# Residual convolution block and codebook search: a search step in another order of maxima, index minima and one-hot, with filler products on TensorE

## What was changed

The order of VectorE's list within a step changes: the index minima of step j-1 stand behind the maximum of tile 0, the one-hot behind the maximum of tile 2, the search of group 0 ahead of the maximum of tile 6. The values that are searched for are listed in another order (`NEEDLES`), so that the minima for the looked-up tiles and for the third tiles need one reduction each: three per step in place of four. Step 13 is searched as a group like those before it. Steps 12 to 14 get a reduction of their own for the third tile of group 0, as step 15 had. TensorE spreads the indices behind tile 2 and looks up behind tile 5; three filler products per step (8 at the start) write to the bank of the spread indices, and nothing reads them. ScalarE's list follows: the spread copy stands behind mark 0, and the two operations of `high` are apart. In the last step the one-hot of step 14 stands behind the search of group 0. GpSimd gathers the third tile of group 0 first in all steps but the last.

```diff
--- before.py
+++ after.py
@@ -177,8 +177,13 @@
 TRIPLE = 3
 LOOKED_UP = 2
 GROUPS = ((0, 1, 2), (3, 4, 5), (6, 7))
-WEIGHTS = ((0, 1, 2), (0, 1, 2), (1, 2))
-DIRECT_STEPS = (JN - 3, JN - 2, JN - 1)
+WEIGHTS = ((0, 1, 2), (0, 1, 2), (0, 1))
+DIRECT_STEPS = (JN - 2, JN - 1)
+
+
+NEEDLES = (6, 2, 0, 4, 5, 1, 3, 100)
+
+THIRD_ALONE = tuple(range(JN - 4, JN))
 IDX_SLOTS = 4
 OUTS = 3
 SCORE_BANKS = 5
@@ -476,6 +481,7 @@
         s_whi = sem("s_whi")
         s_wlo = sem("s_wlo")
         s_mark = sem("s_mark")
+        s_min_last = sem("s_min_last")
         s_hfl = sem("s_hfl")
         s_hfe = [sem(f"s_hfe{m}") for m in range(3)]
         s_ident = sem("s_ident")
@@ -989,6 +995,14 @@
                                          start=(k == members[0]), stop=(k == members[-1]))
                 t.then_inc(s_group, 1)
 
+            def fill(j, times):
+
+
+                wait(pe, s_away, j)
+                for _ in range(times):
+                    nc.tensor.matmul(spreads[0:PARTS * CH, 0:KBLOCKS * PARTS * CH], cparts[:, 0, :],
+                                     cparts[:, :, :].rearrange("p b c -> p (b c)"), start=True, stop=True)
+
             def spread_indices(j):
 
                 pe.wait_ge(s_min, j + 1)
@@ -1121,34 +1135,35 @@
             combine(vsum[1][:, :], 0, 1, s_dev[1], s_var[1])
             pe.wait_ge(s_free, len(GROUP))
             pe.wait_ge(s_kcode, 2)
+            fill(0, 8)
             tile(0, 0)
             tile(0, 1)
             for j in range(JN - 1):
                 tile(j, 2)
                 if j and j - 1 not in DIRECT_STEPS:
                     add_marks(j - 1, 2)
+                if j:
+                    spread_indices(j - 1)
                 tile(j, 3)
                 image_turn(j)
                 tile(j, 4)
                 tile(j, 5)
                 if j:
-                    spread_indices(j - 1)
+                    fill(j, 1)
+                    lookup(j - 1)
                 add_marks(j, 0)
                 tile(j, 6)
+                fill(j, 2)
                 tile(j, 7)
                 add_marks(j, 1)
                 if j < JN - 2:
                     tile(j + 1, 0)
                     tile(j + 1, 1)
-                if j:
-                    lookup(j - 1)
             tile(JN - 1, 6)
             tile(JN - 1, 7)
+            spread_indices(JN - 2)
             image_turn(JN - 1)
-            for k in range(TRIPLE):
-                tile(JN - 1, k)
-            spread_indices(JN - 2)
-            for k in range(TRIPLE, 6):
+            for k in range(6):
                 tile(JN - 1, k)
             add_marks(JN - 1, 0)
             add_marks(JN - 1, 1)
@@ -1218,7 +1233,7 @@
                 act.wait_ge(s_yc, 1)
                 nc.scalar.copy(yh[:, 0].rearrange("p w n -> p (w n)"), yc[:, 0]).then_inc(s_yh, 1)
 
-            def high(r):
+            def centre(r):
 
                 steps = steps_of(r)
                 act.wait_ge(s_band, half_of(steps[-1]) + 1)
@@ -1231,6 +1246,9 @@
                 nc.scalar.activation(pair_c[r % 2][:, 0:len(steps)],
                                      bands[:, :, steps[0]:steps[-1] + 1].rearrange("p w j e i -> p j w (e i)"),
                                      ACT.Identity, bias=nmean2[:, :]).then_inc(s_yc, 1)
+
+            def rounded_pair(r):
+
                 act.wait_ge(s_yc, r + 1)
                 nc.scalar.copy(whole(pair_h, r), whole(pair_c, r)).then_inc(s_yh, 1)
 
@@ -1373,31 +1391,35 @@
                                 low_square()
             first_high()
             stack_high()
-            high(1)
+            centre(1)
+            rounded_pair(1)
             stack_low()
             act.wait_ge(s_yl, 2)
             for g in FIRST_PAIR_BY_ACT:
                 stack_part(act, 1, 1, g, pair_l)
-            for j in range(JN):
-                if j == JN - 1:
-                    image_copy(j)
+            for j in range(JN - 1):
                 mark_maximum(j, 0)
-                mark_maximum(j, 1)
-                if j < JN - 1:
-                    image_copy(j)
-                mark_maximum(j, 2)
-                mark_maximum(j, 3)
                 if j:
                     spread_copy(j - 1)
-                mark_maximum(j, 4)
-                mark_maximum(j, 5)
+                mark_maximum(j, 1)
+                image_copy(j)
+                mark_maximum(j, 2)
                 if j % 2 == 0 and j + 3 < JN:
-                    high(j // 2 + 2)
+                    centre(j // 2 + 2)
+                for k in range(3, 6):
+                    mark_maximum(j, k)
+                if j % 2 == 0 and j + 3 < JN:
+                    rounded_pair(j // 2 + 2)
                 if j not in DIRECT_STEPS:
                     mark_maximum(j, 6)
                     mark_maximum(j, 7)
                 if j:
                     looked_copy(j - 1)
+            spread_copy(JN - 2)
+            image_copy(JN - 1)
+            for k in range(6):
+                mark_maximum(JN - 1, k)
+            looked_copy(JN - 2)
             spread_copy(JN - 1)
             image_copy(JN)
             looked_copy(JN - 1)
@@ -1638,31 +1660,37 @@
                 nc.vector.max_index(direct[:, j % IDX_SLOTS, k - 6, :], top8[:, k, :], work_of(j, k))\
                     .then_inc(s_find, 1)
 
-            def first_of_group(j):
-
-                dve.wait_ge(s_find, searched(j, "group 1" if j in DIRECT_STEPS else "group 2"))
+            def indices(j, group, pattern):
+
+                base = found[:, j % 2, group]
+                return bass.AP(tensor=base.tensor, offset=base.offset + pattern[0], ap=[list(base.ap[0]), *pattern[1]])
+
+            def first_of_groups(j):
+
+                dve.wait_ge(s_find, searched(j, "group 1"))
                 wait(dve, s_bcast, j - 1)
                 if j % 2 == 0 and j >= IDX_SLOTS:
                     dve.wait_ge(s_gather[(j // 2 - 2) % OUTS], gathered(j // 2 - 2))
-                at = found[:, j % 2]
-                pair = at[:, 0:LOOKED_UP]
-                to = icast[:, j % 2, :].rearrange("p (g n) -> p n g", n=2)
-                nc.vector.tensor_reduce(to[:, 0], pair[:, :, 0:8:2], mybir.AxisListType.X, ALU.min)
-                nc.vector.tensor_reduce(to[:, 1], pair.rearrange("p g (a b) -> p g a b", b=4)[:, :, :, 0:2],
-                                        mybir.AxisListType.XY, ALU.min)
-                if j not in DIRECT_STEPS:
-                    nc.vector.tensor_reduce(third[:, j % IDX_SLOTS, 3:4],
-                                            at[:, 2].rearrange("p (a b) -> p a b", b=4)[:, :, 0:2],
-                                            mybir.AxisListType.XY, ALU.min)
-                groups = slice(1, 2) if j == JN - 1 else slice(0, groups_of(j))
-                nc.vector.tensor_reduce(third[:, j % IDX_SLOTS, groups], at[:, groups, 0:4], mybir.AxisListType.X,
-                                        ALU.min).then_inc(s_min, 1)
+                nc.vector.tensor_reduce(icast[:, j % 2, :].rearrange("p (g n) -> p g n", n=2),
+                                        indices(j, 0, (0, [[8, 2], [2, 2], [1, 4]])), mybir.AxisListType.X, ALU.min)
+                first = int(j in THIRD_ALONE)
+                nc.vector.tensor_reduce(third[:, j % IDX_SLOTS, first:2],
+                                        indices(j, first, (1, [[8, 2 - first], [4, 2], [1, 2]])),
+                                        mybir.AxisListType.XY, ALU.min).then_inc(s_min, 1)
+
+            def first_of_last_group(j):
+
+                dve.wait_ge(s_find, searched(j, "group 2"))
+                nc.vector.tensor_reduce(third[:, j % IDX_SLOTS, 2:4], indices(j, 2, (0, [[2, 2], [1, 4]])),
+                                        mybir.AxisListType.X, ALU.min).then_inc(s_min_last, 1)
 
             def third_of_first_group(j):
 
                 dve.wait_ge(s_find, searched(j, "group 0"))
-                nc.vector.tensor_reduce(third[:, j % IDX_SLOTS, 0:1], found[:, j % 2, 0:1, 0:4], mybir.AxisListType.X,
-                                        ALU.min).then_inc(s_third, 1)
+                if j % 2 == 0 and j >= IDX_SLOTS:
+                    dve.wait_ge(s_gather[(j // 2 - 2) % OUTS], gathered(j // 2 - 2))
+                nc.vector.tensor_reduce(third[:, j % IDX_SLOTS, 0:1], indices(j, 0, (1, [[4, 2], [1, 2]])),
+                                        mybir.AxisListType.XY, ALU.min).then_inc(s_third, 1)
 
             def low(r):
 
@@ -1761,42 +1789,44 @@
             dve.wait_ge(s_kcode, 2)
             for j in range(JN - 1):
                 maximum(j, 0)
-                if j and j - 1 in DIRECT_STEPS:
-                    first_of_group(j - 1)
+                if j:
+                    first_of_groups(j - 1)
                 maximum(j, 1)
                 if j and j - 1 not in DIRECT_STEPS:
                     find_group(j - 1, 2)
                 maximum(j, 2)
                 if j and j - 1 not in DIRECT_STEPS:
-                    first_of_group(j - 1)
```

(53 more changed lines are left out.)

## What the kernel has to compute

```python
def _L1_conv_ref(x, codebook):          # codebook (512, 32)
    xf = x.reshape(b * h * w, d)
    dists = sum(xf ** 2) - 2.0 * (xf @ codebook.T) + sum(codebook ** 2)
    idx = jnp.argmin(dists, axis=1)     # the first of equal ones
    return codebook[idx].reshape(b, h, w, d)

x = x + _L0_conv_ref(_gn(x), ...)       # the convolution block
x = x + _L1_conv_ref(_gn(x), codebook)  # the search
```

## The kernel as it stood

| | |
|---|---|
| time, median of 3 runs | 353.63 us (352.99 to 354.74) |
| the profiled execution: time, span of its slowest core (6) | 355.7 us, 353.7 us |
| spans of the 8 cores in it | 348.3 to 353.7 us |
| mean granted TensorE clock of the cores | 0.929 to 0.957 of full speed |
| busy time, core 6: PE, DVE, ACT, POOL | 300.3, 259.2, 169.6, 124.4 us |
| share of the chain that ended last: PE, DVE, ACT | 48%, 36%, 6% |
| costliest line of PE on that chain (L1087, convolutions) | 36% |
| costliest lines of DVE on it (L1627 maxima, L1632 searches) | 16%, 8% |

### Its profile

One profiled execution on the slowest core, in us unless ns is written; L12 is line 12 of the kernel. 1 busy time (PEld: TensorE's weight loads), 2 busy tenths in 40 slices (PEclk: granted clock), 3 DMA queues, 4 the chain that ended last, 5 costly groups with the idle time before them and its releaser, 6 DMA issues.

```text
span 353.7 us, 4315 instructions; the slowest of 8 cores (348.3 to 353.7 us)
## 1 busy us (share of the span) xinstructions
PE 300.3 (85%) x1274; PEld 203.2 (57%) x1282; DVE 259.2 (73%) x603; ACT 169.6 (48%) x299; POOL 124.4 (35%) x153
## 2 busy tenths in 40 slices
PE   6989999999999999999986588686777777677772
PEld 3987777777777777777765334343333333334421
DVE  4678234553157357888658789999999999999881
ACT  2662011620033013335421767868787878784351
POOL 1542300000020000000000447666667676778682
PEclk9999999999999999999999558989999999998666
DMA  6603996333101112311520232343444334423141
GB/s 114 220 25 98 230 237 146 95 74 104 45 17 52 47 44 62 96 44 44 139 63 0 67 87 47 49 74 56 75 70 71 73 63 79 63 45 52 9 40 33
DMA packets 31367, 26.96 MB, mean 76 GB/s; under 512 B 16112, under 2 KB 27632, under 8 KB 31344
## 3 DMA queue, kind: packets, MB, share of 16 engines
q1 hardware_dynamic: 21600, 24.66, 26.9%
q0 software_dynamic: 9216, 1.05, 6.8%
q10 hardware_dynamic: 528, 0.98, 1.2%
HBM read 11.02 MB, written 2.10 MB: 37 GB/s over the span
## 4 chain that ended last, share of the span: by engine, by line
PE 48%; DVE 36%; ACT 6%; issue 5%; DMA 2%; another core or an unknown queue 1%; SPq 1%; ACTq 0%; POOL 0%; DVEq 0%; POOLq 0%
PE ring L1087 36%; DVE top L1627 16%; DVE found L1632 8%; DVE landing L1683 4%; PE score L1087 4%; PE score L988 2%; PE score L903 2%; PE ring L1007 2%; ACT landing L1323 2%; DMA sidep<-hfp 1%; DMA landing<-in_x 1%; ACT hfp L1240 1%; DVE landing L1537 1%; DVE yl L1675 1%; DVE direct L1638 1%
## 5 line engine op out<-in xcount | busy, mean ns | idle before, releaser
L1813 POOL DMA_INDIRECT outc<-in_codebook,third x42 | 65.1, 1550 | 27.9 <-DVE third L1658 17.8
L1323 ACT ACTIVATE landing<-score,top 128x512 bf16<-128x512 f32 x97 | 64.8, 691 | 18.4 <-DVE top L1627 16.9
L1087 PE MATMUL ring<-hfp,wring 128*128 128x512 f32 x288 | 70.2, 403 | 0.5 <-ACT hfp L1340 0.5
L1627 DVE MAX8 top<-score 128x8 f32<-128x512 f32 x102 | 66.7, 679 | 2.0 <-PE score L980 1.9
L1087 PEld LDWEIGHTS ring<-hfp,wring 128*128 128x128 f32 x288 | 54.1, 188 | 15.9 <-issue 1.2
L1463 DVE CAST wring<-outc 128x384 fp32r<-128x384 f32 (+2 forms) x40 | 14.1, 352 | 43.9 <-DMA outc<-in_weights 24.0
L1188 ACT ACTIVATE landing<-ring,prm 128x512 f32<-128x512 f32 x18 | 12.3, 688 | 70.2 <-PE ring L1087 69.4
L980 PE MATMUL score<-cst,yst 98*128 98x512 f32 x57 | 30.4, 572 | 12.4 <-ACT landing L1323 5.1
L988 PE MATMUL score<-landing,weighted 128*128 128x512 bf16 x91 | 30.9, 445 | 5.4 <-ACT landing L1323 3.4
L1087 PE MATMUL ring<-map,wring 128*128 128x512 f32 x116 | 31.6, 401 | 0.1
L980 PE MATMUL score<-cst,hfp 98*128 98x512 f32 x45 | 23.2, 534 | 7.5 <-ACT landing L1323 4.4
(11 more groups left out here) (192 smaller groups left out, 466.6 us busy)
## 6 DMA issues: line engine op xcount, KB each, us to landing
outc<-in_weights SPq DMA_DIRECT2D x34, 192.0 KB, 2.5
hfp<-hfp SPq DMA_DIRECT2D x12, 255.0 KB, 6.0
yst<-hfp SPq DMA_DIRECT2D x46, 64.0 KB
sidep<-hfp SPq DMA_DIRECT2D x18, 127.5 KB, 2.9
landing<-in_x SPq DMA_DIRECT2D x8, 256.0 KB, 7.3
hfp<-yh SPq DMA_DIRECT2D x24, 64.0 KB
out<-outc SPq DMA_DIRECT2D x5, 256.0 KB
hfp<-yl SPq DMA_DIRECT2D x12, 64.0 KB
```

Source lines behind the costliest of these rows:

```text
L1087: t = nc.tensor.matmul(sums[GBANK[key]][:, 0:width, :], wring[rows, p % NR, PLACE[tap, int(term == WLOW)], :], src[rows], start=(i == firs ...
L1323: nc.scalar.activation(mark_of(k), work_of(j, k), ACT.Sign, bias=top8[:, k, 0:1], scale=-1.0).then_inc(s_mark_max, 1)
L1627: nc.vector.max(top8[:, k, :], work_of(j, k)).then_inc(s_top, 1)
L1813: nc.gpsimd.indirect_dma_start(outb[j // 2 % OUTS][:, w * CH:(w + 1) * CH], None, codebook[:, :], bass.IndirectOffsetOnAxis(at, 0), comput ...
```

## Forecast, written ahead of the run

VectorE was taken as the limit of the search's steady steps. Reductions and step 13 together (-1.3 us), the clock at the start (-0.8 us) and the end (-0.3 us) summed to -2.4 us: 351.2 us, range 348.8 to 353.7 us.

## Measured

The kernel now needs 1.6% less time.

The changed kernel takes 348.56 us (median of 6 runs, 348.11 to 358.23), the kernel before 354.0 us in the runs beside it. The ratio is 0.984, 95% interval 0.982 to 0.987: 5.6 us less (4.7 to 6.3), where 2.4 us less was forecast. The one run at 358.23 us is left out of the ratio, since one die ran disturbed in it.

A forecast was written before the change was run, and what follows sets the result against it.

The forecast's parts named there:

- VectorE as the limit of the steady steps: Steady steps of the search: VectorE busy for all 70.00 of 70 us, so only work taken off VectorE saves time.
- The saving per step: VectorE's list in the search: one reduction fewer, about 0.065 us, in about 12 steps, -0.8 us.
- The waits of VectorE on some cores: Start of the search: VectorE idle 2.4 of 19 us; fillers bring the full clock forward, -0.8 us.
- Step 13 as a group: Step 13: one search less, about 0.67 us; extra reductions of steps 12 to 14 give back 0.2 us.
- The end: End of the kernel: GpSimd one gather behind; earlier gather in step 14 and reordered tail may be worth -0.3 us.
- The strongest way to the other side: Index minimum to lookup exceeds its room: VectorE waits 0.4 us in 13 steps, +5.2 us, 356.4 us; slower had chance 0.11.

## Afterwards

### Why the prediction had the direction right and the size wrong

Faster was forecast, by 2.4 us to 351.2 us, and 348.56 us was measured, below the range that began at 348.8 us. The main cause of the outcome lies in the steady steps, where VectorE sets the time: steps 1 to 11 lost 2.80 us of the 5.36 us that the span lost in the mean of the cores. About 2.1 us of it is VectorE's own work, done in less time (1.3 us in the one-hot's comparisons, 0.8 us in one reduction fewer), and 0.7 us is waits that went. The next are the end (1.35 us) and steps 13 and 14 (1.16 us). The split is read from the traces; of its parts only the meeting with the gathers, the fillers and step 13 as a group were tried by runs.

**VectorE as the limit of the steady steps: right.** On the slowest core it was busy for 70.00 of 70 us before and 69.97 us after. Fillers alone, added to the kernel before, gave the full clock and left the steps at 8.85 and 8.25 us.

**The saving per step: the step that failed.** It was priced as one reduction fewer, 0.065 us, 0.8 us in all, and that term measured 0.07 us per step, 0.77 us in steps 1 to 11. But the durations of the other instructions were taken as fixed when their order changed. The four comparisons of the one-hot took 1.185 us per step before (1.149 us on the odd cores) and 1.047 us after. That is 0.12 us per step, 1.32 us in 11 steps, more than the reduction. The cause is GpSimd: the second comparison met a certain moment of a gather in every step and took 0.41 us instead of 0.26 us. With the gathers of eight steps left out of the kernel before, it took 0.26 us and the steps fell by 0.11 to 0.15 us; with the one-hot of the kernel before moved one maximum later and the gathers running they fell by 0.07 to 0.09 us. In the new order the comparisons of steps 2 to 12 start 0.97 us or more behind a gather's start and take 0.26 us each. The Trainium skill, SBUF — State Buffer, "Who interferes with whom", says that a tensor_scalar in a two-port mode and GpSimd share a port pair, and that whoever issues first keeps the other out for the whole instruction. By that rule the traces agree on who meets whom, but not on how long: the comparisons ran at 0.26 us through most of a gather of 1.54 us, and lost 0.12 to 0.15 us at one moment of it. That the comparisons run in such a mode is not shown by any run here.

**The waits of VectorE on some cores: under-rated.** In the kernel before, stretches of half clock (1.2 GHz) made steps 1 to 11 longer by 0.68 us in the mean (94.34 us, against 93.66 us with fillers added to the same kernel); after the change every core takes 91.53 to 91.55 us for them. The prediction counted the clock's cost only at the start, -0.8 us, where -0.04 us came: the full clock came to stay at 205 to 209 us instead of 211 to 219 us on five cores and 236 us on the slowest (on the other two, stretches of half clock returned up to 311 us), but step 0 itself got longer by 0.19 us. The gain lay in the steps behind it: without any filler the new order took 0.46 us more in steps 1 to 11. In the total none of this can be seen: the changed kernel takes the same time without fillers (ratio to the kernel before 0.985) as with them (0.984), and the mean of its cores is 344.0 us without and 344.3 us with them. In the profiled executions two stretches offset it: step 0, which is 0.33 us longer with fillers, and the end, which took 18.61 us with them and 17.67 us without. The end is no cost of the fillers: in another kernel that has them all, and differs only by a short memset on GpSimd in the first twelve steps, it took 17.64 us. So most of the measured gain is not the clock's.

**Step 13 as a group: right, and 0.7 us too small.** It was priced as one search less, 0.67 us, against 0.2 us of added reductions in three steps. Steps 13 and 14 lost 1.16 us. Searching step 13 as a group, added to the kernel before with its one-hot one maximum later, took 1.1 us off these two steps, though only 0.4 us off the whole. The search (0.67 us) is in the 1.16 us; the rest was waits, which were not priced: VectorE stood idle for 0.66 us in these two steps before and for 0.06 us after, in the mean of the cores. Without fillers the two steps took 18.49 us instead of 18.01 us, so a part of it hangs on the clock. The one-hot gained nothing here. In step 13 its comparisons got shorter by 0.14 us on three of the even cores and longer by about 0.11 us on the odd ones, where the last of the four met a gather, and in step 14 the second of the four met one again (0.42 to 0.43 us on three even cores, 0.32 to 0.33 us on the odd ones).

**The end: an earlier GpSimd was seen, the size was wrong.** It was seen that GpSimd was one gather behind, and 0.3 us was written down for the earlier gather and the new order of the tail. Step 15 and what follows lost 1.35 us. In the profiled core of before, GpSimd's last gather ended at 347.53 us and VectorE's last comparison at 347.11 us; after, at 339.27 and 339.38 us. Counted from the start of step 15 in the mean of the cores, the last gather ended at 13.89 us before and 12.21 us after, the store of step 14 went out at 12.11 and 11.35 us, ScalarE's last copy ended at 15.07 and 14.13 us, and the last store went out at 17.08 and 15.72 us. Left out of the sum was the landing, the time from the gather's end on GpSimd to its last packet. The last store waits for it, and in the changed kernel it comes 2.2 to 3.8 us behind the gather's end on seven of eight cores, with the store of step 14 sent 0.2 to 1.0 us behind the gather's start. Where that store goes out later than this, the gather has landed after 1.1 to 1.3 us and the last store goes out 0.07 us behind ScalarE's last copy. So GpSimd's gain does not count one for one. The kernel before with the one-hot later and step 13 as a group, whose list of the last step is the old one, had its last gather 1.9 us later than the kernel before, and the stretch grew only from 19.96 to 20.22 us. How much of the 1.35 us is the earlier gather of step 14 and how much the new order of the last step, which brought copy and store 0.8 to 0.9 us forward, was not tried alone and stays open.

**The strongest way to the other side did not come.** It was that the chain of index minimum, spread, copy, one-hot and lookup would not fit its room, for 5.2 us. With the full clock it fits: the steady steps are within 0.01 us of each other on all cores. At half clock it does not quite, as was foreseen for the first steps: in the changed kernel without fillers VectorE waited 0.30 to 0.36 us in single steady steps of four cores.

### What to carry to other kernels

When the engine that limits a loop is full, its instructions still differ in length with what the others do at that moment: compare the row of one instruction with its shortest peers in the same loop, and a place in the list that is always 0.12 to 0.15 us longer is worth more than an instruction of 0.07 us removed. Here it was 0.10 to 0.14 us for the four comparisons against 0.07 us. Reordering shifts such meetings in every step at once, so the sum of the removed instructions is not the price of a new order. A gain read in two steps is not yet one of the kernel: 1.1 us in steps 13 and 14 left 0.4 us in the total. At the end of a kernel, price each queue that the last store waits for, down to the landing of its transfers, and not only the engine that ends last.

### What was not expected of the hardware

The meeting of VectorE and GpSimd goes both ways. In the changed kernel, where the first comparison starts 1.09 to 1.10 us (in some steps 0.97 us) behind a gather's start, up to five gathers per core were held instead, and the comparisons were not. Core 7:

```profile
268.04 2.31 POOL L1843 DMA_INDIRECT outc<-in_codebook,third  x1 [1.03 <-DVE third L1677]
276.68 2.31 POOL L1843 DMA_INDIRECT outc<-in_codebook,third  x1 [0.89 <-DVE third L1677]
```

These took 2.31 us instead of 1.54 us, 0.77 us more, and cost the steps nothing, as GpSimd had idle time there. Comparisons that started 0.50 to 0.68 us behind a gather's start took 0.45 to 0.64 us each as instructions instead of 0.34 us and ended 1.13 to 1.18 us behind that start, whichever moment they had begun. Three comparisons of one core were the exception: they took 0.34 us, and the gather 0.06 to 0.08 us more.

The last gather, of 128 rows, landed 1.1 to 1.25 us behind its end on GpSimd when a store of 130 packets was issued from SyncE 1.01 us or more behind the gather's start, and 2.3 to 3.8 us behind it when the store was issued 0.2 to 0.8 us behind that start.

GpSimd's first gather of a step started about 0.8 us behind the index minimum that it waited for, and a memset of 0.42 us put ahead of it fitted in that time without moving it.
